# Layer 1's experts: rows sorted by pair of expert groups instead of all sixteen experts for every row

### What does this kernel compute?

```python
s = sigmoid(x2 @ Wg.T)                                # 16 gates per row
g = s.reshape(T, 4, 4)
_, gidx = top_k(g.max(-1), 2)                         # two of the four groups
masked = where(group chosen, g, -inf)
_, idx = top_k(masked, 4)                             # four experts of those two groups
w = s[idx] / sum(s[idx]) * 2.5
for e in range(16):
    we = sum(w * (idx == e))
    h = silu(x2 @ W1[e].T + b1[e]) * (x2 @ W3[e].T + b3[e])
    y = y + (h @ W2[e].T + b2[e]) * we[:, None]
```

### Which lines change?

`l1_ffn` goes, and its work is spread over three stages.

In the mix (`l1_mix`) rows are now also routed, by the new class `PairRoute`. `lag` becomes 15. Per iteration i the lists gain: on VectorE `route.stats(i-4)` between `rows(i)` and `apply(i+1)`; on GpSimd `route.pool_rstd(i-4)` (four instructions) ahead of `ln.pool_rstd(i+1)`; on ScalarE `apply` of i-4 (four instructions, which write the normed rows), `z_out` of i-5 and `logits_out` of i-6; on TensorE the transposes of i-5 and eight small router matmuls. For each of four chunks of 16 tiles, VectorE runs 34 steps, each waiting for the one before, and 16 maxima: `choose_groups` at i = 10 + 4c, `candidates` at 11 + 4c, `choose_experts` at 12 + 4c and `place` at 13 + 4c. Chosen groups, weights and ranks within the row's pair go with the normed row into a row of 136 numbers (128 of the row, 8 weights, already times 2.5 and tanh). From i = 14 + 4c GpSimd scatters the chunk's rows, one indirect DMA per tile, four per iteration, into a table in DRAM with one region for each of the six pairs. A PSUM bank is freed for this: `pool_rows` writes into bank 5 instead of 6. SP loads five small tables at i = 2, and the expert weights at i = 4 in a new layout, by expert group.

`l1_experts` then runs 37 tiles of 256 rows of the sorted table; a tile belongs to one pair. 8192 rows and six pairs give at most 37 such tiles, and all 37 are always run. VectorE first computes the list of tiles in some 25 dependent small steps; SP writes zero rows behind the six regions and loads tiles, three ahead. For each tile GpSimd copies the first weights of the two groups (2 x 128 x 1032 numbers) out of the weights on chip into a ring of three. For each of the tile's 8 experts TensorE does two plain f32 matmuls of 256 columns and two output matmuls of 128 columns; ScalarE one silu of 256 elements; VectorE one product of 256 elements (with the second bias, out of PSUM) and two weighted adds of 128 elements. Per tile come four transposes and two bias matmuls. Results go to DRAM.

In layer 2's attention `AsItIs` becomes `GatheredRows`: GpSimd gathers each tile's rows back, 64 gathers, and VectorE adds them to x, one instruction of 128x512 per group, before the group's statistics.

```diff
@@ l1_mix
+        route = PairRoute(ph, chip, pairs, x_done)
+        LAG = 15
 (gpsimd)
-                straight_on(lambda i, h: ln.pool_rstd(pool, i),
-                             lambda i, h, nxt: ago(i, -1, lambda g: ln.pool_rstd(pool, g)), 3)
+                route.pool_setup(pool)
+                def main(i, h, nxt):
+                    ago(i, 4, lambda g: route.pool_rstd(pool, g))
+                    ago(i, -1, lambda g: ln.pool_rstd(pool, g))
+                    route.pool_scatter(pool, i - 14)
+                straight_on(lambda i, h: ln.pool_rstd(pool, i), main, LAG)
 (tensor)
+                    route.ranks(pe, i - 13)
                     ago(i, 3, lambda g: mix(g, 1 - h))
+                    ago(i, 5, lambda g: route.turn(pe, g))
...
+                    ago(i, 5, lambda g: route.gates(pe, g))
 (scalar)
+                    ago(i, 6, lambda g: route.logits_out(act, g))
                     ago(i, 0, exp_rows)
+                    route.ranks_out(act, i - 13)
...
+                    ago(i, 5, lambda g: route.z_out(act, g))
...
+                    ago(i, 4, lambda g: route.apply(act, g))
+                    route.sigmoid(act, i - 9)
 (vector)
                     ago(i, 0, lambda g: rows(g, h))
+                    ago(i, 4, lambda g: route.stats(v, g))
                     ago(i, -1, lambda g: apply(g, 1 - h))
...
-                straight_on(front, main, 3)
+                    route.choose_groups(v, i - 10)
+                    route.candidates(v, i - 11)
+                    route.choose_experts(v, i - 12)
+                    route.place(v, i - 13)
+                straight_on(front, main, LAG)
@@ PairRoute
+    def pool_rstd(self, pool, i):
+        ln = self.ln
+        reuse(pool, self.z_done, i * G)
+        ln.pool_rstd(pool, i)
+        pool.wait_ge(ln.rstd_done, i + 1)
+        pool.tensor_tensor(self.shift[:, :], ln.mv[:, :, 0], ln.rstd[:, :], ALU.mult).then_inc(self.shift_half, 1)
+        pool.wait_ge(self.shift_half, i + 1)
+        pool.tensor_scalar(self.shift[:, :], self.shift[:, :], -1.0, None, ALU.mult).then_inc(self.shift_done, 1)
+    def step(self, v, c, number, instruction):
+        instruction.then_inc(self.route, 1)
+        v.wait_ge(self.route, c * self.STEPS + number)
@@ l1_experts (gpsimd, tensor, vector)
+                        pool.tensor_copy(w13[:, j % WR, k], w13_all[:, bass.ds(g, 1), :].rearrange("p a f -> p (a f)"))\
+                            .then_inc(w13_copied, 1)
...
+                    for part in range(2):
+                        c = (part * PER + n) * P
+                        mm = pe.matmul(bank[1 + m % HB][:, part * TP:(part + 1) * TP], w13[:, j % WR, k, c:c + P], x_t[:, j % 2],
+                                       start=True, stop=True)
...
+                    v.scalar_tensor_tensor(out=hid[:, m % HK], in0=bank[1 + m % HB][:, TP:2 * TP],
+                                           scalar=w13[:, j % WR, k, b:b + 1], in1=act1[:, m % AK], op0=ALU.add, op1=ALU.mult)\
+                        .then_inc(hid_done, 1)
...
+                            v.scalar_tensor_tensor(out=acc[:, j % 2, t, :], in0=bank[5 + p % 2][:, c:c + D],
+                                                   scalar=xs[:, j % RING, t, D + e:D + e + 1],
+                                                   in1=acc[:, j % 2, t, :] if e else bias[:, j % 2, t, :],
+                                                   op0=ALU.mult, op1=ALU.add).then_inc(added, 1)
@@ GatheredRows
+        v.tensor_tensor(group_of(x, i), self.rows[:, i % 2], group_of(x, i), ALU.add).then_inc(self.joined, 1)
```

More of the change, by code:

```diff
@@ L1339, in l1_ffn, with l1_experts @@
+def l1_experts(chip, ahead, pairs):
     nc, dram, x_all, bank, ident = chip.nc, chip.dram, chip.x_all, chip.bank, chip.ident
-    E, EG, PER = L1_E, L1_GROUPS, L1_E // L1_GROUPS
+    E, NT, TP, PER, STRIDE = pairs.E, pairs.NT, pairs.TP, pairs.PER, pairs.stride
+    EX, LAST = 2 * PER, NT * 2 * PER
+    RING, WR, HB, AK, HK = 5, 3, 4, 3, 4
+    HALF = 2 * PER * P + 2 * PER
     with Phase(chip, "l1ffn") as ph:
[L1342 to L1368, removed]
@@ new lines, in l1_experts @@
+        w2, b2p, w13_all = ahead.tensors
+        steps, numbers = ph.sb("steps", [P, TILES // 2]), ph.sb("numbers", [P, NT])
+        base, ones, spots = pairs.base, pairs.ones, pairs.spots
+        full, n_tiles, ends = ph.sb("full", [P, E, TILES // 2]), ph.sb("n_tiles", [P, E]), ph.sb("ends", [P, E])
+        past, tile_e, before = ph.sb("past", [P, NT, E]), ph.sb("tile_e", [P, NT]), ph.sb("before", [P, NT])
+        kind, from3, from5 = ph.sb("kind", [P, NT]), ph.sb("from3", [P, NT]), ph.sb("from5", [P, NT])
@@ new lines, in store @@
+                def store(j):
+                    sp.wait_ge(added, (j + 1) * EX * 2)
+                    sp.dma_start(rows_out[j], acc[:, j % 2]).then_inc(stored[j % 2], DMA)
+                sp.wait_ge(padded, E * DMA)
+                sp.wait_ge(pairs.scattered, TILES * DMA)
+                for j in range(3):
+                    load_rows(j)
+                for j in range(NT):
+                    if j + 3 < NT:
+                        load_rows(j + 3)
+                    if j >= 1:
+                        store(j - 1)
@@ new lines, in output @@
+                def output(m):
+                    j, e = divmod(m, EX)
+                    k, n = divmod(e, PER)
+                    pe.wait_ge(hid_done, m + 1)
+                    if m % 2 == 0:
+                        reuse(pe, added, (m // 2 - 1) * 4)
+                    for t in range(2):
+                        c = (m % 2 * 2 + t) * D
+                        mm = pe.matmul(bank[5 + m // 2 % 2][:, c:c + D], hid[:, m % HK, t * P:(t + 1) * P],
+                                       w2[:, bass.ds(groups[j][k], 1), n, :].rearrange("p a d -> p (a d)"), start=True, stop=True)
+                    mm.then_inc(made_y, 1)
@@ new lines, in _ @@
+                pe.wait_ge(listed, 5)
+                ahead.wait(pe)
+                turn(0)
+                make_bias(0)
+                for m in range(3):
+                    hidden(m)
+                for m in range(LAST):
+                    j, e = divmod(m, EX)
+                    if j + 1 < NT and e == 1:
+                        turn(j + 1)
+                    if j + 1 < NT and e == 4:
+                        make_bias(j + 1)
+                    if m + 3 < LAST:
+                        hidden(m + 3)
+                    output(m)
@@ new lines, in silu @@
+                def silu(m):
+                    j, e = divmod(m, EX)
+                    k, n = divmod(e, PER)
+                    act.wait_ge(made_h, m + 1)
+                    reuse(act, hid_done, m - AK + 1)
+                    b = 2 * PER * P + n
+                    act.activation(act1[:, m % AK], bank[1 + m % HB][:, 0:TP], ACT.Silu, bias=w13[:, j % WR, k, b:b + 1])\
+                        .then_inc(act1_done, 1)
+                rows_turned(0)
+                keep_bias(0)
+                for m in range(LAST):
+                    j, e = divmod(m, EX)
+                    silu(m)
+                    if j + 1 < NT and e == 2:
+                        rows_turned(j + 1)
+                    if j + 1 < NT and e == 5:
+                        keep_bias(j + 1)
@@ L1686, in _, with next_step @@
-                over_groups(front, main, v)
+                v.wait_ge(w_in, 2 * DMA)
+                made = 0
+                def next_step(instruction):
+                    nonlocal made
+                    made += 1
+                    instruction.then_inc(table, 1)
+                    v.wait_ge(table, made)
+                v.wait_ge(counted, 1)
+                total = bank[7][:, 0:E]
+                v.tensor_tensor(pad_row[:, :], total, base[:, :], ALU.add).then_inc(listed, 1)
+                next_step(v.tensor_tensor(full[:, :, :], steps[:, :].unsqueeze(1).to_broadcast([P, E, TILES // 2]),
+                                          total.unsqueeze(2).to_broadcast([P, E, TILES // 2]), ALU.is_lt))
@@ L1689 @@
+                for m in range(LAST):
+                    make_hidden(m)
+                    if m % 2 == 1 and m >= 3:
+                        add_pair((m - 3) // 2)
+                add_pair(LAST // 2 - 1)
 class Gathered:
```

681 lines of the change are left out of this document (408 added, 273 removed).

### Where does the old version spend its time?

The page is one execution under the profiler, slowest core; times in us unless marked ns, Lnnn a source line. Parts: engine busy times, 40 slices in busy tenths (PEclk is TensorE's granted clock), DMA queues, the critical chain, the costliest instruction groups (busy, mean ns, idle before and its releaser), DMA issues. The chain is left out here.

```text
span 2953.1 us, 62336 instructions
## 1 busy us (share of the span) xinstructions
PE 2366.2 (80%) x21304; PEld 1850.7 (63%) x21304; DVE 1916.8 (65%) x6257; ACT 1404.6 (48%) x2509; POOL 1294.7 (44%) x1382
## 2 busy tenths in 40 slices
PE   4788799598699999999788888339993788878676
PEld 1455522388587788788556666339992466657665
DVE  7788577687567666776559787610002688864588
ACT  1666244232565665566367565214341566645232
POOL 4455178310455455454401344733333666535611
PEclk6888799688899999999889898669996899979888
DMA  7200011420000000000110010112221111100001
GB/s 205 92 19 16 33 43 47 137 76 26 2 1 1 0 0 0 1 1 1 42 52 13 28 34 23 42 49 69 72 71 52 46 38 41 29 3 9 7 22 36
DMA packets 125815, 109.15 MB, mean 37 GB/s; under 512 B 15436, under 2 KB 105702, under 8 KB 124648
## 3 DMA queue, kind: packets, MB, share of 16 engines
q1 hardware_dynamic: 106600, 80.52, 9.0%
q0 software_dynamic: 8192, 16.79, 2.0%
q10 hardware_dynamic: 10752, 8.39, 0.9%
HBM read 70.52 MB, written 35.13 MB: 36 GB/s over the span
## 5 line engine op out<-in xcount | busy, mean ns | idle before, releaser
L1391 POOL TENSOR_TENSOR l1ffn_hid<-l1ffn_act 128x512 f32<-128x512 f32 x256 | 330.3, 1293 | 343.2 <-ACT l1ffn_act L1532 304.7
L1673 DVE SCALAR_TENSOR_TENSOR l1ffn_acc<-bank,l1ffn_w,l1ffn_acc 128x128 f32<-128x128 f32 x960 | 269.4, 343 | 150.2 <-PE bank L1476 140.7
L1476 PEld LDWEIGHTS bank<-l_w_ahead,l1ffn_hid 128*128 128x128 f32 x2048 | 265.3, 191 | 69.3 <-issue 50.5
L1476 PE MATMUL bank<-l_w_ahead,l1ffn_hid 128*128 128x128 f32 x2048 | 271.7, 276 | 38.9 <-DVE l1ffn_acc L1673 38.5
L1529 ACT ACTIVATE l1ffn_act<-scores,l1ffn_b 128x512 f32<-128x512 f32 x256 | 176.1, 688 | 204.7 <-PE scores L221 204.6
L2764 DVE COPY l2ffn_y<-bank 128x512 f32<-128x512 f32 x34 | 23.5, 691 | 243.5 <-PE bank L2669 243.5
L2317 ACT ACTIVATE l_probs_t<-bank 128x512 f32<-128x512 f32 x256 | 139.2, 595 | 85.9 <-PE bank L236 85.9
L2385 DVE TENSOR_REDUCE l_top<-scores 128x16 f32<-128x1024 f32 x128 | 155.1, 1212 | 34.6 <-PE scores L2216 33.2
L219 PE MATMUL scores<-l1ffn_z_high,l1ffn_w_high 128*128 128x512 f32 x384 | 173.6, 452 | 0.0
L2636 POOL COPY l2ffn_w_now<-l_w_ahead 128x512 f32 x136 | 83.4, 613 | 189.3 <-PE scores L2659 181.3
L2388 DVE TENSOR_TENSOR l_probs<-scores,l_top 128x1024 f32<-128x1024 f32 x128 | 156.7, 1225 | 13.4 <-PE bank L236 0.5
(11 more groups left out here) (445 smaller groups left out, 6139.2 us busy)
## 6 DMA issues: line engine op xcount, KB each, us to landing
l2ffn_xs<-scratch_l_in SPq DMA_DIRECT2D x136, 64.0 KB, 1.8
scratch_l_out<-l2ffn_y SPq DMA_DIRECT2D x34, 256.0 KB, 2.3
x_all<-scratch_x SPq DMA_DIRECT2D x32, 256.0 KB, 5.0
l_ctx_t<-in_ctx_t SPq DMA_DIRECT2D x32, 256.0 KB, 2.9
l_w_ahead<-in_l_w SPq DMA_DIRECT2D x3, 2048.0 KB, 12.4
x_all<-in_x SPq DMA_DIRECT2D x16, 256.0 KB, 5.9
l0mix_ctx<-in_ctx SPq DMA_DIRECT2D x16, 256.0 KB, 6.0
scratch_x<-l0mix_x_out ACTq DMA_DIRECT2D x16, 256.0 KB, 3.6
```

The lines of the kernel that those rows point to most:

```text
L1391: pool.tensor_tensor(hid[:, e % K], act1[:, e % K], act3[:, e % K], ALU.mult)\
L1476: mm = pe.matmul(bank[5 + k][:, t * D:(t + 1) * D], hid[:, e % K, t * P:(t + 1) * P], w2[:, e, :], start=True, stop=True)
L1673: mm = v.scalar_tensor_tensor(out=acc[:, t, :], in0=y, scalar=w[:, h, t, e:e + 1], in1=before, op0=ALU.mult, op1=ALU.add)
```

### What were the times without the change?

| what | us |
|---|---|
| three runs, median (lowest to highest) | 2958.49 (2958.07 to 2960.27) |
| the profiled execution, its own time | 2954.87 |
| its span in the profile | 2953.1 |
| layer 1's mix in it | 551.4 to 743.7 |
| layer 1's experts in it | 743.7 to 1457.0 |
| layer 2's attention, up to the barrier before its experts | 1457.0 to 1949.3 |

### What happened to the run time?

The kernel now needs 2.8% less time.

The changed kernel takes 2876.94 us in the median of four runs, the kernel before 2959.38 in runs beside it; the ratio is 0.9717 (95% interval 0.9698 to 0.9735). That is 82 us less, where 116 were forecast. The profiled execution has a span of 2875.4 us, 77.7 less than before.

| stretch | before | after | change | forecast |
|---|---|---|---|---|
| layer 1's mix, first instruction to last addition to x | 551.4 to 741.88 | to 811.21 | +69.3 | +71 |
| from there to the experts' first instruction | 1.8 | 70.7 | +68.9 | +63 |
| layer 1's experts | 713.3 | 465.5 | -247.8 | -262 |
| layer 2's attention | 492.4 | 521.6 | +29.3 | +12 |
| the rest | 1003.8 | 1006.3 | +2.5 | 0 |

A forecast was written before the change was run, and what follows sets the result against it. TensorE was taken to bound layer 1's expert stage, with the mix closer to a tie between TensorE and VectorE. Experts -262, mix +134, layer 2's attention +12 sum to -116: 2842 us, own range 2810 to 2875, 8-in-10 range 2780 to 2912.

The forecast's parts named there:

- The routing inside the loop: Layer 1's mix loop: 48 us from stats and waits before apply, 14 + 9 from the selection: +71 (50 to 105).
- The stall: VectorE in layer 1's mix: apply starts 3.65 us after the stats, instead of after 0.67 of idle.
- The selection's prices: VectorE in the mix: unit prices per step and maximum, 14 us per chunk of 16 tiles.
- Rival B: Mix: GpSimd's order costs little, waits fall where VectorE would wait for TensorE anyway; loop +35, kernel 2806 us; chance 0.12.
- Rival C: Mix: TensorE falls to the low clock and needs 18 us per iteration; +53, kernel 2895 us; chance 0.12.
- Rival S: Mix's tail: VectorE holds up scatters, 0.67 us more on each of 16; +11, kernel 2853 us; chance 0.06.
- The tail: End of layer 1's mix: 48 scatters, 60 us on GpSimd, plus 2.97 for the last landing: +63 (50 to 78).
- The expert stage: Layer 1's experts: start 17.3, tiles 425, filling and end 9; 451 us against 713, -262 (-250 to -268).
- Rival D: Expert loop: TensorE waits in each expert and runs below full clock; break-even 14.6 us per tile, clock 0.79; chance 0.10.
- Layer 2's attention: Its start +8 for gathers and first join, fifteen more joins 11 us with a third showing, +4: +12 (5 to 25).

### Why was the prediction right, and where it was off?

The direction, the range (2780 to 2912) and the largest terms held; the gain was 82 us instead of 116. The time lies 2 us above the forecast's own range (2810 to 2875).

*The routing inside the loop* came as worked out. The stall, put at 3.65 us from the earlier trace rows by following GpSimd's list step by step, measured 3.68. The iteration was put at 14.2, on a base of 9.8, and was mostly 14.4 to 14.7, on a base of about 10.2 (the 9.8 had taken in the shorter first iterations): about 4.3 more, against 4.36. The shares were misplaced: with the stall gone the iterations are 10.6 to 10.8, so the statistics alone cost some 0.5 and not 1.38, and the order the rest. The selection's prices cover 31 of its 34 steps. The 28.6 us that the loop keeps with the right order (741.9 to 770.5) are then mostly the selection, forecast at 23.

*Rival B* (the order costs little) is out: some 40 us hung on it (42 by the medians, 37 by the ratios). *Rival C* named a clock that did fall, to 0.74. The Trainium skill ("TensorE: Matmul & The Clock Gate", section "HAM oscillation — how this bites in real kernels") says that TensorE falls back to the low clock when waits stand between its bursts; the two rows for 600 to 700 us agree, 0.74 with the wait and 0.85 without. What the rival gave for the time was wrong: it put an iteration at 18 us, which was 14.5 and was set by VectorE's stall; the clock was a result of it.

*Rival S*: the mix's scatters have a median of 0.962 us and a worst of 1.606, where the earlier trace rows had 0.958 and 1.630:

```profile
L1457 POOL DMA_INDIRECT scratch_l_in<-l_r_rows,l_r_slot_in x64: 957/962/1606, 767.4 to 874.5; - x64
```

All 64 together took 2.1 us more than 64 times the median, so the rival's 11 us are not there. The Trainium skill ("SBUF — State Buffer", section "SBUF: two separate sides") says that VectorE in a two-port mode keeps GpSimd from writing descriptors; whether that lies behind the few long ones, no run here shows.

*The tail* was 48 scatters at 1.26, 60 us, and the last starts 63.3 us after the last addition. What was missed lies behind it: 2.97 was taken for the way to the barrier from the earlier trace rows, and it was 6.5 (875.46 to 881.95). The prediction called it the last landing; the run with the landing awaited shows that it is mostly GpSimd's drain. A duration from one stage's end does not hold for another's.

*The expert stage* gained 14 us less. Its start was 17.8 us (forecast 17.3), and the prices of the passes were right to a hundredth. The 9 us for filling the pipe, the last adds, the last store and the barrier came from no row. From the first hidden pass to the end of the last output pass are 443.3 us, where the sum has 425 and 4, and from there to the next stage 4.4, where it has 5.1: the miss is in the tiles. TensorE's timeline over one tile shows what was not in the sum:

```profile
1109.65 1.03 PE L1750 MATMUL scores<-l1ffn_x_t,l1ffn_w 128*128 128x256 f32 x4
1110.52 0.61 PE L1762 MATMUL bank<-l_w_ahead,l1ffn_hid 128*128 x4
1110.96 1.03 PE L1750 MATMUL scores<-l1ffn_x_t,l1ffn_w 128*128 128x256 f32 x4
...
1113.14 0.61 PE L1762 MATMUL bank<-l_w_ahead,l1ffn_hid 128*128 x4
1113.67 0.71 PE L1737 MATMUL bank<-l_b2p_ahead,l1ffn_w_t 8*128 x4
1114.31 1.13 PE L1750 MATMUL bank<-l1ffn_x_t,l1ffn_w 128*128 128x256 f32 x4
...
1120.52 0.61 PE L1762 MATMUL bank<-l_w_ahead,l1ffn_hid 128*128 x4
1121.08 0.41 PE L1728 MATMUL scores<-ident,l1ffn_xs 128*128 128x128 f32 x2
1121.32 0.38 PE L1730 MATMUL scores<-ident,l1ffn_xs 128*8 128x128 f32 x2
1121.54 1.03 PE L1750 MATMUL scores<-l1ffn_x_t,l1ffn_w 128*128 128x256 f32 x4
```

From tile to tile are 11.89 us (1109.65 to 1121.54; the steady tiles take 11.89 to 12.06, in the median 11.93). An expert is 1.31 (1109.65 to 1110.96; 1.32 forecast). The bias takes from 1113.58, where four output passes would let the next start, to 1114.31, and the passes behind it take 0.10 more than usual (1.13 against 1.03): 0.83 instead of 0.45. The transposes take from 1120.96 to 1121.54, 0.58 instead of 0.45. So around the bias TensorE loses 0.38 us and around the transposes 0.13, 0.51 a tile; less the 0.09 that eight experts are cheaper, 37 tiles make 15.5 us of it. No run shows what fills these gaps. *Rival D* needed 14.6 us per tile or a clock below 0.79; the clock was 1.00.

*Layer 2's attention* is the term that failed: +12 forecast, +29.3 measured. Three things were missing. The price of the start was taken from the pitch of layer 3's gathers and not from what stands ahead of them in GpSimd's list: the wait for the bias, the first group's rstd ahead of the second group's gathers, and a weight load on the same way (14 us instead of 8). A join was counted with a third of its time although VectorE had 20% idle; some 9 us show, where 4 of 11 were counted. And GpSimd's drain was not priced.

### What carries over to other kernels?

When a step is laid ahead of another on an engine that was nearly idle, follow its list: whoever waits for the later step now waits for what the earlier one waits for, and swapping two lines was worth some 40 us here. For the start of a stage, read what stands ahead of the first gather on its own engine, not only the gathers' pitch. When a clock falls together with busy time, look for the wait first.

### What did the runs show of the hardware?

GpSimd's drain at the end of a block that issued indirect DMAs takes time of its own: 5.3 us behind 64 scatters in the mix, with all of them landed before it began. Behind layer 2's 128 scatters it ended 1.9 us after the last of them, and 8.4 us when the same block also held 64 gathers. The gathers alone do not do it: behind layer 3's 128 gathers, long landed, it ended 1.4 us after GpSimd's last instruction, and in the kernel before's mix, with no indirect DMA, 0.1 us after it. No run shows what sets it.
